# Per-tile VectorE operations of a graph layer merged into single instructions with broadcast operands

## The diff under test

Eight groups of VectorE instructions that went tile by tile are each written as one instruction over all their tiles. The comparison was a `tensor_scalar` of `iota` (int16) with one column of `dst` for each 128x128 matrix; it becomes one `tensor_tensor` for each half, 128x512, with `iota` repeated over the four matrices and `dst` repeated over the 128 columns. The residual adds, the multiplies and adds of both layer norms, the query scaling and the bias add go from five 128x256 instructions each to one of 128x1280. The values computed and the semaphores are the same.

```diff
--- before.py
+++ after.py
@@ -929,9 +929,8 @@
                     wp = v.snap(pr // (1 << 19) * AP_, min_val=0, max_val=NT * AP_)
                     for h in range(2):
                         v.wait_ge(S["half_used"], (n + n0) * 2 + (h + 1))
-                        for j in range(GH * h, GH * (h + 1)):
-                            i = v.tensor_scalar(oh[:, j, :], iota[:, bass.ds(w128, P)], dst[:, bass.ds(g4 + j, 1)], None, ALU.is_equal)
-                        i.then_inc(S["oh_half"], 1)
+                        v.tensor_tensor(oh[:, GH * h:GH * (h + 1), :], iota[:, bass.ds(w128, P)].unsqueeze(1).to_broadcast([P, GH, P]),
+                                        dst[:, bass.ds(g4 + GH * h, GH)].unsqueeze(2).to_broadcast([P, GH, P]), ALU.is_equal).then_inc(S["oh_half"], 1)
                     v.wait_ge(S["added"], n + n0 + (1 + L))
                     r = acc[:, bass.ds(wp, AP_)]
                     v.tensor_tensor(r, r, ps[:, bass.ds(((n + n0 + 1) % 2) * B + 6 * B, AP_)], ALU.add).then_inc(S["added"], 1)
@@ -1061,9 +1060,7 @@
                         do(v.reciprocal(den, den))
                         do(v.tensor_tensor(flat(Hs).rearrange("p (h f) -> p h f", f=HD), ps[:, 0:CT * D].rearrange("p (h f) -> p h f", f=HD),
                                            den.unsqueeze(2).to_broadcast([P, CT * H, HD]), ALU.mult))
-                        for j in range(CT):
-                            i = v.tensor_tensor(Z[:, j, :], Hs[:, j, :], XN[:, j, :], ALU.add)
-                        do(i)
+                        do(v.tensor_tensor(flat(Z), flat(Hs), flat(XN), ALU.add))
 
                         def norm(z, w, r, n, nb, gi, last, k):
                             for j in range(CT):
@@ -1080,12 +1077,8 @@
                             if nb is tmp:
                                 segment(L, c * parts + at0, n0, k + 1, k + 2)
                             held(n, c + 1)
-                            for j in range(CT):
-                                i = v.tensor_tensor(last[:, j, :], nb[:, j, :], lng[:, gi, :], ALU.mult)
-                            do(i)
-                            for j in range(CT):
-                                i = v.tensor_tensor(last[:, j, :], last[:, j, :], lng[:, gi + 1, :], ALU.add)
-                            return i
+                            do(v.tensor_tensor(last, nb, lng[:, gi, :].unsqueeze(1).to_broadcast([P, CT, D]), ALU.mult))
+                            return v.tensor_tensor(last, last, lng[:, gi + 1, :].unsqueeze(1).to_broadcast([P, CT, D]), ALU.add)
 
                         do(norm("b_sum1_stats", "b_std1", "b_scale1", "b_normed1", tmp, 0, X1[:], 2))
                         segment(L, c * parts + at0, n0, 4, 6)
@@ -1093,22 +1086,16 @@
                         do(v.tensor_tensor(flat(Z), flat(X1), ps[:, 3 * B:3 * B + CT * D], ALU.add))
                         v.sem_inc(S["b_y_read"], 1)
                         do(norm("b_sum2_stats", "b_std2", "b_scale2", "b_normed2", N2, 2, N2, 6))
-                        for j in range(CT):
-                            i = v.tensor_tensor(rows(c, j), rows(c, j), N2[:, j, :], ALU.add)
-                        do(i)
+                        do(v.tensor_tensor(rows(c), rows(c), N2, ALU.add))
                     else:
                         ch.loop(c, 3)
                         segment(L, c * parts + at0, n0, 1, 2)
                         held("b_den_in_psum", c + 1)
                         do(v.tensor_scalar(flat(ex), ps[:, 0:KD * CN], 1e-6, None, ALU.max))
                         do(v.reciprocal(flat(ex), flat(ex)))
-                        for j in range(CT):
-                            q = slice(j * D, (j + 1) * D)
-                            i = v.tensor_tensor(QT[:, q], QT[:, q], flat(ex)[:, q], ALU.mult)
-                        i.then_inc(S["b_q_scaled"], 1)
-                        for j in range(CT):
-                            i = v.tensor_tensor(rows(c, j), rows(c, j), brow[:, 0, :], ALU.add)
-                        do(i)
+                        v.tensor_tensor(QT, QT, flat(ex), ALU.mult).then_inc(S["b_q_scaled"], 1)
+                        r = rows(c)
+                        do(v.tensor_tensor(r, r, brow[:, 0, :].unsqueeze(1).to_broadcast([P, CT, D]), ALU.add))
                         segment(L, c * parts + at0, n0, 2, 3)
                         held("b_y_in_psum", c + (NC + 1))
                         v.tensor_tensor(rows(c), rows(c), ps[:, 3 * B:3 * B + CT * D].rearrange("p (j f) -> p j f", f=D), ALU.add).then_inc(S["b_y_read"], 1)
```

## The computation

```python
def _L0_gnn_ref(feat, W_self, W_neigh, src, dst):
    h_self = feat @ W_self
    h_sparse = _maxk(feat @ W_neigh, 32)
    summed = jax.ops.segment_sum(h_sparse[src], dst, num_segments=n)
    deg = jax.ops.segment_sum(jnp.ones((src.shape[0],)), dst, num_segments=n)
    return h_self + summed / jnp.maximum(deg, 1.0)[:, None]

def _L0_mix_ref(x, Wqkv, ln1_g, ln1_b, W1, b1, W2, b2, ln2_g, ln2_b):
    ...
    z = 1.0 / (jnp.einsum('nlhd,nhd->nlh', q, ksum) + EPS_ATTN)
    t = jnp.einsum('nlhd,nhmd,nlh->nlhm', q, kv, z).reshape(n, f, c)
    x1 = layer_norm(t + x, ln1_g, ln1_b)
    h = jax.nn.gelu(jnp.einsum('nfc,oc->nfo', x1, W1) + b1, approximate=False)
    y = jnp.einsum('nfc,oc->nfo', h, W2) + b2
    return layer_norm(y + x1, ln2_g, ln2_b)

def _L1_mix_ref(x, Wq, Wkv, Wproj, bproj):
    ...
    D_inv = 1.0 / jnp.maximum(jnp.einsum('bhnd,bhd->bhn', q, k_sum), 1e-06)
    attn = jnp.einsum('bhnd,bhde->bhne', q, context) * D_inv[..., None]
    return jnp.einsum('bnc,oc->bno', out, Wproj) + bproj

x = x + _L0_gnn_ref(xn, ...) + _L0_mix_ref(xn[None], ...)[0]
x = x + _L0_ffn_ref(_layernorm(x)[None], ...)[0]
x = x + _L1_gnn_ref(xn, edge_index, ...) + _L1_mix_ref(xn[None], ...)[0]
x = x + _L1_ffn_ref(_layernorm(x)[None], ...)[0]
```

## Where the time went without the edit

| | |
|---|---|
| time, median of 3 runs | 1796.46 us (1793.5 to 1796.49) |
| the profiled execution | 1796.49 us, span 1794.7 us |
| TensorE (PE) busy | 1339.2 us, 75% |
| VectorE (DVE) busy | 828.4 us, 46%, 2765 instructions |
| GpSimd (POOL) busy | 882.5 us, 49% |
| ScalarE (ACT) busy | 377.5 us, 21% |
| chain that ended last | PE 61%, of it L1438 26%; DVE 16%; issue 7% |
| mean granted TensorE clock | 0.854 of full speed |

### Profiler output for the unedited kernel

One profiled execution on the slowest core, in us unless ns is written; L12 is line 12 of the kernel. 1 busy time (PEld: TensorE's weight loads), 2 busy tenths in 40 slices (PEclk: granted clock), 3 DMA queues, 4 the chain that ended last, 5 costly groups with the idle time before them and its releaser, 6 DMA issues.

```text
span 1794.7 us, 24470 instructions
## 1 busy us (share of the span) xinstructions
PE 1339.2 (75%) x5630; PEld 1043.3 (58%) x5631; DVE 828.4 (46%) x2765; ACT 377.5 (21%) x594; POOL 882.5 (49%) x922
## 2 busy tenths in 40 slices
PE   4778788878889954287067887777879983399996
PEld 3657567656667743176045555566667772176674
DVE  7974565555545575021412224665565443023314
ACT  3422222122210051032322120000000041224331
POOL 2137777777777601300577777776667302301011
PEclk8989899989999955587568898898889985699998
DMA  8523333333343300586434343343233102524320
GB/s 309 221 69 116 105 118 117 103 118 104 104 135 103 87 1 18 162 251 216 136 120 134 120 134 119 118 118 104 86 91 104 56 1 98 173 73 134 111 82 22
DMA packets 103888, 205.99 MB, mean 115 GB/s; under 512 B 18560, under 2 KB 66127, under 8 KB 102812
## 3 DMA queue, kind: packets, MB, share of 16 engines
q0 software_dynamic: 42768, 115.15, 21.6%
q1 hardware_dynamic: 61068, 90.26, 15.0%
HBM read 161.04 MB, written 45.86 MB: 115 GB/s over the span
## 4 chain that ended last, share of the span: by engine, by line
PE 61%; DVE 16%; issue 7%; ACT 4%; POOL 4%; DVEq 3%; SPq 2%; DMA 2%; POOLq 0%; ACTq 0%
PE ps L1438 26%; PE ps L1622 6%; PE ps L1611 6%; PE ps L1420 4%; PE ps L1327 2%; DVE TE L1104 2%; POOL slots L529 2%; DVE Wk L1002 2%; PE ps L1520 2%; PE ps L1554 2%; DVE m L999 2%; PE ps L1353 2%; PE ps L1321 2%; PE ps L1534 1%; POOL ring L536 1%
## 5 line engine op out<-in xcount | busy, mean ns | idle before, releaser
L504 POOL DMA_INDIRECT ring<-table,src x784 | 752.5, 960 | 271.4 <-issue 249.3
L1438 PE MATMUL ps<-ring,oh 128*128 x2336 | 583.4, 407 | 107.5 <-DVE oh L933 93.9
L1438 PEld LDWEIGHTS ps<-ring,oh 128*128 128x128 f32 x2336 | 466.1, 204 | 219.8 <-issue 149.0
L933 DVE TENSOR_SCALAR oh<-iota,dst 128x128 f32 x1168 | 258.9, 308 | 351.3 <-PE ps L1438 252.3
L546 POOL DMA_INDIRECT out_dram<-Wk,oidx x32 | 31.5, 985 | 209.9 <-DVEq L1275 188.4
L1622 PE MATMUL ps<-ring,acc 128*128 128x256 f32 (+1 forms) x512 | 112.7, 381 | 0.8 <-ACT acc L801 0.8
L1611 PE MATMUL ps<-xT,ring 128*128 128x489 f32 x256 | 108.7, 584 | 1.1 <-issue 1.1
L1622 PEld LDWEIGHTS ps<-ring,acc 128*128 128x128 f32 (+1 forms) x512 | 94.4, 186 | 17.2 <-ACT acc L801 1.5
L1321 PE MATMUL ps<-ident,XN 128*128 128x128 f32 x200 | 35.9, 346 | 91.1 <-ACT XN L592 58.7
L1257 DVE TENSOR_TENSOR Wk<-ps,lng 128x768 f32<-128x768 f32 x7 | 6.7, 958 | 192.7 <-PE ps L1622 192.7
L1321 PEld LDWEIGHTS ps<-ident,XN 128*128 128x128 f32 x200 | 32.1, 187 | 92.1 <-issue 66.3
(11 more groups left out here) (301 smaller groups left out, 1754.6 us busy)
## 6 DMA issues: line engine op xcount, KB each, us to landing
ring<-w_dram SPq DMA_DIRECT2D x16, 1024.0 KB, 7.2
ring<-table,src POOLq DMA_INDIRECT x784, 2.8
slots<-acc SPq DMA_DIRECT2D x4, 1792.0 KB, 8.2
xT<-xnT_d SPq DMA_DIRECT2D x10, 640.0 KB, 4.6
ring<-ew_dram SPq DMA_DIRECT2D x32, 192.5 KB, 2.7
acc<-ew_dram SPq DMA_DIRECT2D x24, 192.5 KB, 2.7
xnT_d<-xT SPq DMA_DIRECT2D x7, 640.0 KB, 3.9
slots<-acc SPq DMA_DIRECT2D x4, 1040.0 KB, 10.7
```

Source lines behind the costliest of these rows:

```text
L504: gp.indirect_dma_start(ring4[:, g % R, j, 0:D], None, table[L], bass.IndirectOffsetOnAxis(ap=src[:, t:t + 1], axis=0)).then_inc(slot_in[g ...
L933: i = v.tensor_scalar(oh[:, j, :], iota[:, bass.ds(w128, P)], dst[:, bass.ds(g4 + j, 1)], None, ALU.is_equal)
L1438: i = mm(ps[:, bass.ds(((n + n0) % 2) * B + 6 * B, AP_)], oh[:, j, :], ring[:, bass.ds((g % R) * (GT * AP_) + j * AP_, AP_)], start=j == 0 ...
```

## Timing with the edit

New time over old: 1.0093, so slower.

The kernel after takes 1810.95 us (median), the kernel before 1796.47 us in the same comparison: ratio 1.0093, 95% interval 1.0081 to 1.0105. It is slower by 14.5 us; the two profiled spans, 1794.7 and 1811.6 us, differ by 16.9.

The account below looks back on a forecast made before the run. TensorE was taken to bound the pair loops, so only its waits for VectorE at loop entries and nearby chains could shrink: 4.7 + 1.4 + 2.3 + 1.8 = 10.2 us, plus a little, giving 1786 us, range 1776 to 1793.

Parts of the forecast that it names:

- The durations: VectorE: a comparison half falls from 0.87 to 0.69 us; five 256-column adds or multiplies, 1.77 us, become one of 1.49 us.
- The other side: Merged comparison runs below plain rate or waits for GpSimd's row fetches: 1.7 us a half, about 1817 us; slower: 0.06.
- What bounds the stretch: Pair loops: TensorE sets the pace, about 1.8 us for half a pair; VectorE needs less to refill the freed half.
- The loop itself: Inside the pair loops a faster comparison only lengthens VectorE's idle time; gains come only at loop entries and chains around them.
- my sum: Gains at loop entries and the chains around them: 4.7, 1.4, 2.3 and 1.8 us, together 10.2 us.
- The waits for a first half and for Kb: TensorE's 26 waits for a first half shrink by 4.7 us, its waits for Kb in five chunks by 2.3 us.
- the residual add before such a wait: Merged Z add before one first-half wait in each of five chunks: 0.28 us each, 1.4 us.

## Review

### Why the prediction was wrong

I forecast 1786 us and faster with a chance of 0.82; it came out slower, at a ratio of 1.0093 (1.0081 to 1.0105), 1810.95 us.

**The main cause.** VectorE's merged instructions read two inputs from SBUF, and an indirect row gather that GpSimd starts while such an instruction runs is held up, by what is left of the instruction less 0.13 us. The 784 gathers took 960 ns each before and 1007 after, 36.9 us more in all. In layer one they run end to end with 0.30 us between them, so their last one starts 23.4 us later, and the pair loops there last 23.3 us longer (463.0 to 486.3 us). Layer two gained 6.2 us; GpSimd waited 20.2 us there for TensorE before the change, and not at all after it. The difference of the profiled spans is 16.9 us. That the second SBUF input is what does it is seen inside the changed kernel, where of the gathers that start during a 128x1280 instruction 39 of 40 are held with both inputs in SBUF and 0 of 22 with one in PSUM. It was also shown by giving the merged comparison its destinations from a copy in PSUM (of 16 groups only, so the sums come out wrong) and leaving its width and nearly its length: the gathers fell to 953 ns, and with the comparison alone merged the kernel took 1790.83 us, ratio 0.9965 (0.9952 to 0.9978) to the kernel before. That the delay reaches the end through GpSimd's pace was shown by leaving out one gather in eight: with the same hold-ups (37.2 us in all) the kernel after then took 1755.62 us, the kernel before with one gather in eight left out 1793.64 us.

The Trainium skill, page "SBUF — State Buffer", section "Who interferes with whom", says that a VectorE instruction with two SBUF inputs contends with a GpSimd instruction that reads SBUF, because its second input comes through the read interface that the two share. By that rule the gather, which reads its row numbers (`src`) from SBUF, has to wait; the traces agree: 1.22 us for a gather that starts 0.29 us into a comparison with both inputs in SBUF, 0.95 us at the same offset with one input in PSUM. In its section "SBUF: two separate sides" the page also says that whichever of the two starts first has the shared ports for its whole instruction and the other is fully blocked. The trace shows less than that: a comparison that starts 0.29 us after a gather keeps its 0.69 us, and a gather that starts inside a comparison is lengthened by 0.13 us less than the rest of it.

**Step by step.**

- *The durations.* A half of the comparison was put at 0.69 us and a merged 256-column group at 1.49 us; they measured 0.692 and 1.49 us. Right. The half before the change was put at 0.87 us; on average it took 0.90, as part of its `tensor_scalar` instructions are slowed beside gathers.
- *The other side.* I named it, that the comparison might wait for GpSimd's row fetches, and dismissed it since the 256-column adds ran at an undisturbed 420 ns beside those fetches. That looked at the wrong engine. The merged comparisons kept their 692 ns on average; it is the gathers that wait. Their own durations had to be read, and before the change they already showed a maximum of 1852 ns over a median of 946. The 256-column instructions with two SBUF inputs held gathers as well, 34 of the 47 that started inside one, but by at most 0.26 us and by 4.3 us in all; those that start inside a 128x1280 one after the change lose 19.1 us. Inside the comparisons they lost 4.1 us before and 27.3 after.
- *What bounds the stretch.* This is the step that failed. "TensorE sets the pace" inside the pair loops missed that GpSimd works with no spare time in layer one: 392 gathers at 0.95 us and a 0.30 us pause are 490 us, and from the first at 121.2 us that alone leads to about 611 us, where the last one started at 617.8. The delay of the gathers, which the sum had at nothing, cost layer one 23.3 us. The lines of TensorE and GpSimd ended almost together. Relieving only VectorE's side (the comparison merged, its destinations in PSUM) gave layer one 1.1 us, relieving only GpSimd (one gather in eight left out) gave it nothing, and with the whole change added to that its loops fell from 466.1 to 448.2 us.
- *The loop itself.* The claim that a faster comparison only adds idle time inside the loops was wrong. With gathers out of the way a pair fell from 3.73 to 3.53 us in the stretch read, by less pause between pairs, and that is in no row of waits. Of the 38.0 us that the change is worth when GpSimd keeps up, 17.7 lie at the 81 pairs that directly follow another, which I had at zero, and 20.5 at the loop entries and the work between, for which my sum was 10.2 us. Both terms were too small, and what makes up the 20.5 us was not separated further.
- *The waits for a first half and for Kb.* Predicted to shrink by 4.7 us, with 1.4 more for the residual add before such a wait, and by 2.3 us; they shrank by 7.0 and 1.8 us. Right in kind and size, and outweighed.

**The parts.** The merged comparison alone took 1799.57 us (ratio 1.002, 1.0009 to 1.0032), the other merges alone 1806.33 us (1.0048, 1.0031 to 1.0064). The comparison costs the gathers 22.8 us; layer one grows by 12.7 us and layer two earns 9.6 back. The norm, residual, scaling and bias merges cost them 16.9 us, by 40 instructions of 1.5 us, and earn hardly anything: layer one grows by 13.2 us, layer two earns 2.5. TensorE's clock is not the cause: the mean granted clock was 0.846 after and 0.854 before in the profiled runs, but at one and the same 0.857 a run of the kernel before took 1793.14 us and three of the kernel after 1810.35 to 1813.48 us. In the profiled run the clock fell where TensorE waited for gathers (0.86 from 513 to 610 us of the changed kernel, 0.98 in the same stretch with one gather in eight left out).

### What to carry to other kernels

Before merging small VectorE instructions, look at what GpSimd does beside them: if it issues indirect DMAs back to back, each wide instruction with two SBUF inputs delays a gather that starts inside it by nearly what is left of it, so one long instruction costs more than several short ones of the same sum. With one operand in PSUM such an instruction delayed no gather here. The narrow `tensor_scalar` form delayed them little (by at most 0.12 us, 4.1 us in all in the kernel before), but was slowed by them itself. For each stretch compare the end of every engine's own line of work, also of one that no wait names: two lines that end together hide each other, and relieving one shows next to nothing. And a short pause called issue between the turns of a loop may be a handshake with another engine that a faster partner shortens.

### What the runs showed of the hardware that I had not expected

- A gather on GpSimd is sensitive at its start only. Starting 0.29 us into a 0.69 us comparison it took 1.22 us in place of 0.95; with 0.29 us of its own behind it when the comparison began it took 0.95. The loss was the rest of the instruction less 0.13 us, within 0.01 us, in 149 gathers of the kernel after. The longest gather after the change took 2237 ns.
- In the first 0.04 us of a comparison it is the other way round: the 7 gathers of the kernel after that started there kept their 0.95 us, and the comparison took 0.73 to 0.76 us in place of 0.69. The one gather of 40 that a 128x1280 instruction did not hold had started 0.04 us into it.
- All others that started during a gather kept their length within 0.03 us: the 292 took 692 ns on average beside gathers, 686 ns with the second input in PSUM. The `tensor_scalar` comparisons of the kernel before were:

```profile
L933 DVE TENSOR_SCALAR oh<-iota,dst x1168: 266/282/529, 165.1 to 1424.1; 128x128 f32 x195
```

  The 298 of them that started 0.45 to 0.75 us into a gather took 384 ns on average and up to 529, the other 870 took 283 ns. Part of what merging them gains is that this ends.
- 128x512 comparisons with an int16 input and two broadcast inputs ran at the plain rate of an f32 tensor_tensor (692 ns, 688 from the line through 420 ns at 256 and 1491 ns at 1280 columns).
